# Cross-attention and folded feed-forward on 8 cores: order of key rounding, weight load and V's waits in the front

## What was changed

Three edits in the front, with the same arithmetic. ScalarE rounds key bank 0 ahead of the wait for `wv`, and bank 1 between the second and third part of `wv`. SyncE issues the load of `w3` right behind the stacking of key bank 0, and each of the query stacks 2 and 3 goes right before its key stack. TensorE's V passes of the first bank wait for each part of `wv`'s remainder, and no longer for all four before the first pass.

```diff
             sp.dma_start(wv_raw[:, :, :], wv).then_inc(wv_in, 16)
             stack_q(1)
             stack_k(0, 0)
-            stack_q(2)
+            sp.dma_start(w3_raw[:, :, :], w3).then_inc(w3_in, 16)
             stack_k(0, 1)
-            sp.dma_start(w3_raw[:, :, :], w3).then_inc(w3_in, 16)
-            stack_q(3)
-            stack_k(0, 2)
-            stack_k(0, 3)
+            for m in (2, 3):
+                stack_q(m)
+                stack_k(0, m)
...
                 if n < V_PASSES:
-                    if n == 0:
-                        pe.wait_ge(wv_l, KC)
+                    if part == 0 and which == 0:
+                        pe.wait_ge(wv_l, kc + 1)
...
             high_q(3)
+            high_k(0, 0)
             act.wait_ge(wv_in, 16)
             for kc in range(KC):
                 high(wv_hi[:, kc, :], wv_raw[:, kc, :], wv_h)
-            for m in range(HG):
-                high_k(0, m)
+                if kc == 1:
+                    high_k(0, 1)
+            high_k(0, 2)
+            high_k(0, 3)
```

## The computation

```python
q = _split_heads(layernorm(x) @ W_q.T + b_q)      # 16 heads of 32
k = _split_heads(ctx @ W_k.T + b_k)
v = _split_heads(ctx @ W_v.T + b_v)
scores = einsum('bhqd,bhkd->bhqk', q, k) / sqrt(32)
attn = softmax(where(mask == 0, -inf, scores))
x = x + merge_heads(attn @ v) @ W_o.T + b_o
h = layernorm(x) @ weight @ aux_weight1 @ aux_weight2
x = x + tanh(h + bias)
```

## Baseline

| | |
|---|---|
| median of 3 runs | 164.69 us (163.51 to 165.14) |
| profiled execution's own time | 162.51 us |
| its span, slowest core (core 3) | 160.7 us |
| spans of cores 0 to 7 | 159.8, 159.3, 156.9, 160.7, 160.1, 157.3, 159.4, 160.3 us |
| busy share of span, core 3 | PE 90%, DVE 63%, POOL 54%, ACT 48% |
| PE busy within 49 to 52 us | core 3: 0.73 us, core 7: 1.42, core 0: 2.03, core 2: 3.00 |
| wait of the first score tile for `ks` | cores 0 and 4: 2.1 us, core 1: 1.2, core 5: 0.8, core 2: none listed |
| mean busy share of the DMA engines, core 3 | 0.65 in 46 to 49 us, 1.06 in 49 to 52 us |

### Its profile

How to read it: one execution, slowest core, us unless ns; L and a number is a source line. 1 busy time by engine, 2 the same in 40 slices (tenths; PEclk the granted TensorE clock), 3 DMA queues, 4 the chain that set the end, 5 groups by cost and what they waited for, 6 DMA issues and landing times.

```text
span 160.7 us, 2016 instructions; the slowest of 8 cores (156.9 to 160.7 us)
## 1 busy us (share of the span) xinstructions
PE 145.1 (90%) x720; PEld 98.0 (61%) x720; DVE 100.5 (63%) x213; ACT 77.8 (48%) x116; POOL 87.4 (54%) x57
## 2 busy tenths in 40 slices
PE   0299997999994999899989999999998999999991
PEld 0267886888872888588855535454333327888890
DVE  0389848665052887688768558799460509489853
ACT  3125329683451008222259688668959664021341
POOL 1067259991290006603993998979699970000080
PEclk9999999999999999999999999999999999999998
DMA  5999992078929999977015000000000003000015
GB/s 138 240 289 361 246 293 54 10 196 241 216 92 227 223 345 227 231 163 265 0 51 214 4 0 0 4 0 0 6 4 2 0 4 69 4 2 0 4 72 189
DMA packets 7472, 18.82 MB, mean 117 GB/s; under 512 B 1154, under 2 KB 1954, under 8 KB 6690
## 3 DMA queue, kind: packets, MB, share of 16 engines
q1 hardware_dynamic: 7074, 17.57, 40.1%
q0 software_dynamic: 320, 1.05, 2.2%
q10 hardware_dynamic: 64, 0.03, 0.1%
HBM read 11.11 MB, written 1.05 MB: 76 GB/s over the span
## 4 chain that ended last, share of the span: by engine, by line
PE 72%; DMA 9%; POOL 8%; DVE 3%; ACT 3%; issue 1%; SPq 1%; ACTq 0%; POOLq 0%
PE ps L457 9%; PE ps L393 7%; PE ps L509 7%; PE ps L422 7%; PE ps L412 7%; PE ps L548 7%; PE ps L525 7%; DMA w_raw<-in_w 6%; POOL sums L831 5%; PE ps L382 5%; PE ps L384 5%; PE ps L383 5%; PE ps L432 4%; DMA const<-in_constants 4%; POOL w_lo L814 3%; DVE m_run L955 2%
## 5 line engine op out<-in xcount | busy, mean ns | idle before, releaser
L955 DVE TENSOR_REDUCE m_run<-ps 128x1 f32<-128x512 f32 x64 | 43.6, 690 | 14.5 <-PE ps L393 13.5
L831 POOL TENSOR_TENSOR sums<-prob 128x2048 f32<-128x2048 f32 x7 | 32.1, 4593 | 6.0 <-ACT prob L681 6.0
L681 ACT ACTIVATE prob<-ps 128x1024 f32<-128x1024 f32 x32 | 31.1, 1024 | 8.6 <-PE ps L412 6.7
L393 PE MATMUL ps<-ks,qs 97*128 97x512 f32 x64 | 25.7, 412 | 2.6 <-DMA ks<-kst_lo 2.3
L412 PE MATMUL ps<-qs,ks 99*128 99x512 f32 x64 | 19.8, 412 | 0.4 <-DVE m_run L955 0.3
L393 PEld LDWEIGHTS ps<-ks,qs 97*128 97x128 f32 x64 | 11.8, 188 | 11.6 <-issue 5.2
L422 PE MATMUL ps<-prob,vals 128*32 128x512 f32 x128 | 16.3, 599 | 0.0
L412 PEld LDWEIGHTS ps<-qs,ks 99*128 99x128 f32 x64 | 11.0, 189 | 7.1 <-ACT prob L681 3.0
L882 POOL TENSOR_TENSOR y_out<-y_out,x 128x512 f32<-128x512 f32 x3 | 3.9, 1292 | 20.7 <-ACT y_out L792 20.7
L814 POOL TENSOR_TENSOR w_lo<-w_raw,w_hi 128x512 fp32r<-128x512 f32 x4 | 5.0, 1282 | 13.5 <-ACT w_hi L653 13.5
L982 DVE STREAM_TRANSPOSE den<-ps 128x512 f32<-128x512 f32 x4 | 2.9, 717 | 12.8 <-PE ps L432 12.8
(11 more groups left out here) (135 smaller groups left out, 326.6 us busy)
## 6 DMA issues: line engine op xcount, KB each, us to landing
pair_raw<-in_w SPq DMA_DIRECT2D x4, 512.0 KB, 9.0
qs<-qst_hi SPq DMA_DIRECT2D x8, 256.0 KB, 7.7
ks<-kst_hi SPq DMA_DIRECT2D x8, 256.0 KB, 9.3
x_sb<-in_x SPq DMA_DIRECT2D x1, 1024.0 KB, 10.5
wq_raw<-in_wq SPq DMA_DIRECT2D x2, 512.0 KB, 13.5
wk_raw<-in_wk SPq DMA_DIRECT2D x1, 1024.0 KB, 19.3
qs<-qst_lo SPq DMA_DIRECT2D x4, 256.0 KB, 7.7
wv_raw<-in_wv SPq DMA_DIRECT2D x1, 1024.0 KB, 9.3
```

The source lines that it names most:

```text
L393: M.matmul(ps[:, nat_bank(turn), :], qs[0:MASK_ROW + 1, h, qt * P:(qt + 1) * P], ks[0:MASK_ROW + 1, h, :], start=True, stop=True).then_inc ...
L681: A.activation(prob[:, u % 4, 2 * half:2 * half + 2, :], ps[:, 2 * half:2 * half + 2, :], ACT.Exp, scale=SCALE).then_inc(exp_done, 1)
L831: G.tensor_tensor(sums[:, pair % 2, :, :], prob[:, u % 4, :, :], prob[:, u % 4 + 1, :, :], ALU.add).then_inc(sum_done, 1)
L955: V.tensor_reduce(dst, ps[:, nat_bank(turn), :], AX, ALU.max).then_inc(nat_done, 1)
```

## On the chip

Run time went down by 3.1%.

The kernel after took 159.18 us (median; 158.99 to 162.33) beside 164.10 us (163.40 to 165.14) for the kernel before: ratio 0.969, 95% interval 0.961 to 0.977, so 2.3 to 3.9% faster. The profiled execution has a span of 157.2 us on its slowest core, 155.1 to 157.2 over the eight, where before it was 156.9 to 160.7.

A forecast was written before the change was run, and what follows sets the result against it. TensorE's own stream was taken to set the pace from the key projection to about 82 us; 2.3 + 0.6 = 2.9 us, taken as 2.6, gave 164.7 - 2.6 = 162.1 us, between 160.5 and 164.0.

The forecast's parts named there:

- The keys' wait: Before the first score tile on core 3: stack out 4.2 us earlier, keys near 49 us, nearly all of 2.3 us gone.
- w3's 0.6 us: Before the first pass with w3 on core 3: load issued some 8 us earlier, so the 0.6 us wait goes.
- V's passes waiting for wv part by part: In V's passes: waits part by part worth at most 0.2 us, as V began right behind the key projection.
- The sum: Core 3's front: 2.3 us for keys plus 0.6 us for w3 give 2.9 us, taken as 2.6 us.
- the half-clock stretch of another core: Core 7, 14 us behind its gap at clock 0.91: 9% is 1.3 us, which a shorter gap may give back.
- delays that stay: Slowest core's front: some delay stays, so 2.6 us is taken instead of 2.9 us.
- The rival: Key stack served together with wv and w3: keys at 52.5, 0.9 us later, about 165.6 us; slower by over 1%: 0.04.

## Looking back

### Why the prediction was right in direction and too small in size

The main cause of the measured gain is that the first stacked keys' DMAs go out 4.2 us sooner behind the end of their bank, because ScalarE rounds key bank 0 as soon as it is complete and no longer behind wv. That removed most of both TensorE's idle time before the first score tile, up to 2.3 us a core, and the 3.4 us at half clock that followed it on most of the cores that idled longest. On a core that had both in the trace of before, the step from V to the first score tile fell from 3.49 to 0.91 us and the step to the first w3 pass from 15.85 to 14.24: 4.2 us. On the slowest core of the trace of before, which had idled 2.3 us but kept its clock, the same two steps gave 1.8 + 0.8 us.

- **The keys' wait: right in kind, a little too good.** The forecast let rounding start at the bank's end and the keys land near 49 us, and counted nearly all of the 2.3 us. Rounding started 0.04 us behind the bank's end, and the score tile ran at 48.74 with 0.5 us of waiting left. That the 49 was met is partly luck: the core was 1.1 us earlier in this trace, so the keys came 9.6 us behind the bank's end, not the 8.8 forecast. In a second trace of the kernel after one core still waited 1.3 us. With only the rounding order changed the kernel took 161.09 us beside 162.96.
- **w3's 0.6 us: right where it was counted.** The forecast had the load of w3 issued some 8 us earlier and its wait gone. It was issued 9.1 us earlier, 8.0 when counted from the bank's end, and the wait is gone. With everything but the rounding edit the kernel took 162.22 us beside 162.96. Part of that gain may not need w3's new place: its load follows the key stacks in the queue, and with only the rounding order changed seven of eight traced cores had no wait for w3 either, on a chip where TensorE came to V late. How much that is at full clock is open.
- **V's passes waiting for wv part by part, at most 0.2 us: right as far as it was seen.** With the single wait put back in the kernel after, no core waited for wv's remainder, on a chip where TensorE came to V late. In the trace of before one core did, 0.2 us.
- **The sum: wrong, and this is the step that failed.** The forecast added 2.3 us for the keys and 0.6 us for w3 on the slowest core of one trace, which had no lowered clock. It priced the half-clock stretch of another core at 1.3 us, as something that "may" come back there, and left it out of the sum; then it took 0.3 us off for delays that stay. The 2.9 us held for that core: its stages gained 2.7. The stretch, the term left out, cost 1.6 us (15.85 against 14.24 us), and a core with gap and stretch gained 4.2. The time is that of the slowest of eight cores, a different one from run to run, and such cores mostly set it. In a trace of the kernel before on a second chip the slowest core had both, 2.3 us idle and then a clock of 0.50. In 10 of 13 further runs of it there the slowest core had a mean clock of 0.990 or less, where 3.4 us at 0.50 in a span of 160 us make 0.989. Between these runs and four of the kernel after the mean over the cores fell from 159.3 to 156.9 us, but the slowest core from 161.9 to 157.9 on average, because the spread between slowest and mean shrank from 2.6 to 1.0 us. A smaller part of the miss is the starting point: the forecast subtracted from 164.7 us, and with one more run the median of before is 164.10.
- **Is the lower clock the gap's doing?** Shown: eight extra matmuls in the gap, with the keys as late as before, left 4 of 80 core executions at a mean clock of 0.990 or less, against 29 of 104 without them, and none of the eight traced cores at 0.50. The time stayed (ratio 0.998), as this filler also costs 1.8 us on cores that had no gap, and w3's wait of 0.5 to 0.7 us comes back where the clock no longer hides it. Half clock and w3's wait overlap, so neither fix alone yields both: from the first score tile to the first w3 pass a core with the stretch took 15.85 us, one with w3's wait instead 15.10, one with neither 14.24. The change removed the keys' wait and w3's wait together.
- **The rival, the keys served so slowly beside wv and w3 that they land later than before: did not come true, but part of it is there.** The median transfer into the stack took 10.5 us instead of 9.5, and the first stack 8.1 us from issue to use instead of 5.7. That ate 2.4 of the 4.2 us by which it went out sooner, and not all of them.

The Trainium skill's page "TensorE: Matmul & The Clock Gate" (Part 1, on the clock gate) has an idle array at half the pulses, 1.2 GHz, and a busy one at 2.4. The traces agree in the level: 0.50 behind the gap, 1.00 where it is filled.

The size depends on the chip. Ratios were 0.969 (0.961 to 0.977) and 0.979 (0.974 to 0.984) in two comparisons where the clock was 1.00 up to the gap. On another chip, whose cores already ran at 0.81 for 7 to 14 us between 20 and 44 us, the parts were worth 1.9 and 0.7 us: TensorE, slower, came to V later by about 1 us, and less of the gap was left. The kernel after as a whole was not timed there; with only V's single wait put back it was worth 1.1 us, in runs of which 8 of 10 had a further stretch at 0.81 on two cores or more. The parts were not timed apart at full clock, so their shares of the 4.0 to 4.9 us are read from the traces alone. Part of the first comparison also remains unexplained: the profiled pair differs by 3.5 us, the medians by 4.9. And in that pair core 3 began its query projection 1.1 us earlier after (25.08 against 26.20), in a stage that the change leaves alone; such starts spread over about 2 us between cores in both kernels (24.18 to 26.20 before, 23.92 to 26.13 after).

### What to carry to other kernels

Work that feeds a DMA goes ahead of work that waits for one: here an engine's program order held a finished bank for over 4 us behind a load. Price an idle gap of TensorE with the stretch behind it, in steps of 1 us and on every core, and put it into the sum for the slowest of the cores. A core that the trace shows slowest in one execution is one sample: compare cores with and without the gap instead.

### What the runs showed of the hardware

A gap of TensorE of 2.07 to 2.29 us was followed by some 3.4 us at a granted clock of 0.50 on 5 of 7 cores, so it cost up to 1.6 us more than its length; the two others kept 1.00 behind 2.27 and 2.29 us. Gaps of 1.3 us or less were not followed by it on any of nine cores. The idle length alone does not decide.

A second, different reduction to 0.81 began each time while TensorE was busy. It was seen on all eight cores of one chip in four kernels, for about 7 us twice or about 14 us once, and in none of the traces of the other two sessions. The Trainium skill's page "TensorE: Matmul & The Clock Gate" (Part 1) tells of a peak-current limiter that takes a whole die to 13/16 of 2.4 GHz and holds it while the load lasts. The traces agree in the level, and early on in the extent, as each die's four cores fell alike. They do not agree in two things: the later stretch of 40 to 56 us showed on two cores of one die only, and the stretches that lasted beyond 27 us ended with TensorE still busy.
